# A six-bank PSUM ring that also serves the small steps, and stacked reloads in two halves of the heads

## What was changed

The bank that served the small steps becomes the ring's sixth. Ten kinds of small step (nine per unit and one per sequence) now take the ring's next bank when they come, and the context's projections at the start use psF. The reload of KS and QS goes in twelve transfers, first the six for heads 0 to 7, then the six for heads 8 to 15, with a semaphore for each half; `max` step 0 waits for the first half and `max` step 16 for the second. In every stacked reload, that of the cross-attention's keys and queries too, each row is cut into two pieces.

```diff
-RING = 5
+RING = 6
-MISC_READ = {
-    "tail_flip": ("on_done", lambda x, i: x.nth()),
...
-}
 RING_READ = {
...
+    "tail_flip": (1, "on_done", lambda x, i, n: x.nth()),
+    "tail_back": (1, "ont_done", lambda x, i, n: x.nth()),
+    "tail_project": (1, "resid_done", lambda x, i, n: x.nth()),
+    "tail_turn": (1, "x1T_done", lambda x, i, n: x.nth()),
+    "tail_query": (1, "qc_full", lambda x, i, n: x.nth()),
+    "join_flip": (1, "jon_done", lambda x, i, n: x.nth()),
+    "join_back": (1, "jont_done", lambda x, i, n: x.nth()),
+    "join_project": (1, "jresid_done", lambda x, i, n: x.nth()),
+    "gate_flip": (1, "x2T_done", lambda x, i, n: x.nth()),
+    "prep_turn": (1, "xpT_done", lambda x, i, n: x.batch(1, 1)),
...
-        psF, psO, misc = bank[RING:]
+        psF, psO = bank[RING:]
...
-            def load_plain(dst, rows, done):
-                for other in range(PARTS):
-                    r = other * PARTS * HD
-                    sp.dma_start(dst[r:r + PARTS * HD, :, :].rearrange("p h n -> p (h n)"),
-                                 rows.rearrange("a (d h) n -> (a d) (h n)", h=H)).then_inc(s[done], 16)
+            def halves(rows):
+                return rows.rearrange("p (c n) -> p c n", c=2)
+            def of_heads(rows, c, many):
+                return rows.rearrange("a (d c h) n -> a d c (h n)", c=H // many, h=many)[:, :, c].rearrange("a d x -> (a d) x")
+            def load_rows(dst, rows, at_row, done, c=0, many=H):
+                sp.dma_start(halves(dst[at_row:at_row + PARTS * HD, c * many:(c + 1) * many, :].rearrange("p h n -> p (h n)")),
+                             halves(of_heads(rows, c, many))).then_inc(s[done], 16)
...
-                        for part in range(PARTS):
-                            sp.wait_ge(s[f"k_saved{part}"], x.batch(16, 16))
-                            load_part(KS, part, k_d, "kq_moved")
-                        sp.wait_ge(s["q_saved"], x.batch(PARTS * 16, PARTS * 16))
-                        load_plain(QS, q_d, "kq_moved")
+                        for c in range(2):
+                            for part in range(PARTS):
+                                if c == 0:
+                                    sp.wait_ge(s[f"k_saved{part}"], x.batch(16, 16))
+                                load_rows(KS, k_d[part], part * PARTS * HD, f"kq_moved{c}", c, H // 2)
+                            if c == 0:
+                                sp.wait_ge(s["q_saved"], x.batch(PARTS * 16, PARTS * 16))
+                            for other in range(PARTS):
+                                load_rows(QS, q_d, other * PARTS * HD, f"kq_moved{c}", c, H // 2)
...
-                        load_plain(query_memory(x)[0], qc_d, "qc_moved")
+                        for other in range(PARTS):
+                            load_rows(query_memory(x)[0], qc_d, other * PARTS * HD, "qc_moved")
...
-                        if i == 0:
-                            te.wait_ge(s["kq_moved"], x.batch(NLOAD * 16, NLOAD * 16))
+                        if i % HT == 0:
+                            te.wait_ge(s[f"kq_moved{i // HT}"], x.batch(NLOAD * 16, NLOAD * 16))
...
                         te.wait_ge(s["x1_done"], x.nth())
+                        dst = bank_in_turn(place, name, x, i)
                         for t in range(T):
-                            last = turn(misc[:, t * P:(t + 1) * P], x1[:, x.par, t, :], ident[:, :])
+                            last = turn(dst[:, t * P:(t + 1) * P], x1[:, x.par, t, :], ident[:, :])
```

More of the change, by code:

```diff
@@ L444, in decoder_program @@
             ctx_turned ctxT_ok kc_proj kc_full kc_hi kc_rest kc_mid kc_low kc_saved kc_moved vc_proj vc_done
-            xp_done prep_turned xpT_done kq_proj kqv_taken kq_hi kq_rest kq_mid kq_low q_saved k_saved0 k_saved1 k_saved2 kq_moved v_proj
+            xp_done prep_turned xpT_done kq_proj kqv_taken kq_hi kq_rest kq_mid kq_low q_saved k_saved0 k_saved1 k_saved2 kq_moved0 kq_moved1 v_proj
             scores maxed max_split max_turned mrow_done mrow_moved0 mrow_moved1 scoresT exped value_done
@@ L518, in save_thrice @@
                 return sp.dma_start(dst.rearrange("a p n -> p a n"), parts.unsqueeze(1).to_broadcast([P, PARTS, parts.shape[-1]]))
[L520 to L524, removed]
             def number(u):
@@ L549, in walk @@
                     elif name == "prep_project":
-                        ge(sp, "kq_moved", x.batch(NLOAD * 16))
+                        for c in range(2):
+                            ge(sp, f"kq_moved{c}", x.batch(NLOAD * 16))
                         for part, ready in enumerate(("kq_hi", "kq_mid", "kq_low")):
@@ L571, in walk @@
                             for part in range(PARTS):
-                                load_part(KcS, part, kc_d, "kc_moved")
+                                load_rows(KcS, kc_d[part], part * PARTS * HD, "kc_moved")
                     elif name == "turn_max":
@@ L606, in context @@
                 for b in range(B):
-                    last = turn(misc[:, b * NCTX:(b + 1) * NCTX], ctx_sb[:, b, :], ident[0:NCTX, 0:NCTX])
+                    last = turn(psF[:, b * NCTX:(b + 1) * NCTX], ctx_sb[:, b, :], ident[0:NCTX, 0:NCTX])
                 last.then_inc(s["ctx_turned"], 1)
                 te.wait_ge(s["ctxT_ok"], 1)
-                mm(misc[:, 0:B * NCTX], wsq[:, CK, :], ctxT, start=True, stop=True).then_inc(s["kc_proj"], 1)
+                mm(psF[:, 0:B * NCTX], wsq[:, CK, :], ctxT, start=True, stop=True).then_inc(s["kc_proj"], 1)
                 for b in range(B):
@@ L617, in walk @@
             def walk(steps, before):
-                misc_last = next((step for step in reversed(before) if step[0] in MISC_READ), None) if before else None
                 held = ring_held(steps, before)
@@ L631, in walk @@
                 for name, x, i, place in in_turn(steps, before):
[L632 to L639, removed]
                     if name == "prep_turn":
                         te.wait_ge(s["xp_done"], x.batch(1, 1))
+                        dst = bank_in_turn(place, name, x, i)
                         for t in range(KC):
-                            last = turn(misc[:, t * P:(t + 1) * P], xp[:, t, :], ident[:, :])
+                            last = turn(dst[:, t * P:(t + 1) * P], xp[:, t, :], ident[:, :])
                         last.then_inc(s["prep_turned"], 1)
@@ L657, in walk @@
                             context()
-                            misc_last = "context"
                     elif name == "max":
                         g, j, t = i // 8, i % 8 // 2, i % 2
-                        if i == 0:
-                            te.wait_ge(s["kq_moved"], x.batch(NLOAD * 16, NLOAD * 16))
+                        if i % HT == 0:
+                            te.wait_ge(s[f"kq_moved{i // HT}"], x.batch(NLOAD * 16, NLOAD * 16))
                         q0 = x.par * U + t * P
@@ L703, in walk @@
                                 c, q = (t * 2 + half) * P, half * U + t * P
-                                last = turn(misc[:, c:c + P], OT[:, k, q:q + P], ident[:, :])
+                                last = turn(dst[:, c:c + P], OT[:, k, q:q + P], ident[:, :])
                         last.then_inc(s[done], 1)
@@ L708, in walk @@
                         te.wait_ge(s[ready], x.nth())
+                        dst = bank_in_turn(place, name, x, i)
                         for t in range(T):
-                            last = turn(misc[:, t * P:(t + 1) * P], On[:, k, t, :], ident[:, :])
+                            last = turn(dst[:, t * P:(t + 1) * P], On[:, k, t, :], ident[:, :])
                         last.then_inc(s[done], 1)
@@ L715, in walk @@
                         te.wait_ge(s[ready], x.nth())
+                        dst = bank_in_turn(place, name, x, i)
                         for t in range(T):
-                            last = mm(misc[:, t * P:(t + 1) * P], OnT[:, k, t * P:(t + 1) * P], wsq[:, w, :], start=True, stop=True)
+                            last = mm(dst[:, t * P:(t + 1) * P], OnT[:, k, t * P:(t + 1) * P], wsq[:, w, :], start=True, stop=True)
                         last.then_inc(s[done], 1)
@@ L725, in walk @@
                         te.wait_ge(s["x1T_done"], x.nth())
-                        mm(misc[:, 0:U], wsq[:, CQ, :], x1T[:, :], start=True, stop=True).then_inc(s["qc_proj"], 1)
+                        mm(bank_in_turn(place, name, x, i)[:, 0:U], wsq[:, CQ, :], x1T[:, :], start=True, stop=True).then_inc(s["qc_proj"], 1)
                     elif name == "tail_scores":
@@ L757, in walk @@
                         te.wait_ge(s["x2_done"], x.nth())
+                        dst = bank_in_turn(place, name, x, i)
                         for t in range(T):
-                            last = turn(misc[:, t * P:(t + 1) * P], x2[:, x.par, t, :], ident[:, :])
+                            last = turn(dst[:, t * P:(t + 1) * P], x2[:, x.par, t, :], ident[:, :])
                         last.then_inc(s["gate_flipped"], 1)
@@ L819, in context @@
```

(22 more changed lines are left out.)

## What the kernel has to compute

```python
x = x + pe[:, :S, :]
q = (x @ wq + bq).reshape(B, S, H, Hd).transpose(0, 2, 1, 3)   # k, v alike
scores = jnp.einsum('bhqd,bhkd->bhqk', q, k) / math.sqrt(Hd)
out = jnp.einsum('bhqk,bhkd->bhqd', jax.nn.softmax(scores, axis=-1), v)
h = out.transpose(0, 2, 1, 3).reshape(B, S, D) @ wo + bo + x
attn = layernorm(h) * gamma + beta
x = layernorm(x + attn)

scores = jnp.einsum('bhsd,bhnd->bhsn', Q, K) / SCALE           # K, V from the 77 context rows
topk_scores, topk_indices = jax.lax.top_k(scores, 32)
weights = jax.nn.softmax(topk_scores, axis=-1)
x = layernorm(x + gathered_values(weights, V) @ Wo.T + bo)

topv, topi = jax.lax.top_k(jax.nn.softmax(xt @ wg), 2)
for e in range(E):
    out = out + comb[:, e:e+1] * ((jax.nn.silu(xt @ w1[e]) * (xt @ w3[e])) @ w2[e])
x = layernorm(x + out)
```

## Baseline

| | |
|---|---|
| median of three runs | 912.53 us (911.18 to 915.34) |
| the profiled execution | 911.37 us, its span 909.2 us |
| TensorE (PE) busy | 726.8 us (80%) |
| VectorE (DVE) busy | 689.4 us (76%) |
| ScalarE (ACT) busy | 470.8 us (52%) |
| GpSimd (POOL) busy | 313.0 us (34%) |
| chain that ended last, by engine | DVE 43%, PE 28%, DMA 11%, issue 7%, ACT 5%, POOL 4% |

### Its profile

One profiled execution on the slowest core, in us unless ns is written; L12 is line 12 of the kernel. 1 busy time (PEld: TensorE's weight loads), 2 busy tenths in 40 slices (PEclk: granted clock), 3 DMA queues, 4 the chain that ended last, 5 costly groups with the idle time before them and its releaser, 6 DMA issues.

```text
span 909.2 us, 15407 instructions
## 1 busy us (share of the span) xinstructions
PE 726.8 (80%) x4590; PEld 498.7 (55%) x4590; DVE 689.4 (76%) x3925; ACT 470.8 (52%) x922; POOL 313.0 (34%) x302
## 2 busy tenths in 40 slices
PE   3399623578889787998799787998798789799796
PEld 2034312334667366754577365755566466678685
DVE  4477099789977999679976999689967996995200
ACT  3046622338444864468345854477355845655643
POOL 6000224012432336332433345341432344533453
PEclk9569756669989999999989999999899999989999
DMA  5600173400010007100010017000010001000000
GB/s 174 140 2 3 41 301 105 110 2 7 1 36 2 7 25 182 33 4 12 1 35 1 9 47 172 20 14 1 2 35 1 8 1 36 1 7 0 6 1 6
DMA packets 23725, 36.25 MB, mean 40 GB/s; under 512 B 2399, under 2 KB 21779, under 8 KB 22035
## 3 DMA queue, kind: packets, MB, share of 16 engines
q1 hardware_dynamic: 22923, 28.98, 12.5%
q10 hardware_dynamic: 720, 6.30, 1.7%
HBM read 25.45 MB, written 9.62 MB: 39 GB/s over the span
## 4 chain that ended last, share of the span: by engine, by line
DVE 43%; PE 28%; DMA 11%; issue 7%; ACT 5%; POOL 4%; SPq 1%; DVEq 0%; POOLq 0%; ACTq 0%
DVE Sc L1166 18%; PE bank L788 10%; DVE top_next L1171 9%; DMA QS<-parts_q 6%; PE bank L664 4%; PE bank L794 4%; DVE top_first_sb L1151 4%; DVE nmax L1111 3%; PE bank L680 2%; DMA pool_mem<-parts_qc 1%; DMA parts_k<-kq_p 1%; PE bank L694 1%; DVE yT L1082 1%; PE bank L736 1%; DVE Ec L1178 1%
## 5 line engine op out<-in xcount | busy, mean ns | idle before, releaser
L1043 POOL TENSOR_TENSOR hh<-xe_mem 128x512 f32<-128x512 f32 x128 | 164.8, 1288 | 286.1 <-ACT xe_mem L809 263.1
L1111 DVE TENSOR_REDUCE nmax<-bank 128x1 f32<-128x512 f32 x256 | 165.7, 683 | 70.9 <-PE bank L664 69.9
L1166 DVE MATCH_REPLACE8 Sc<-top_next,Sc 128x77 f32<-128x77 f32 x768 | 161.0, 223 | 0.0
L809 ACT ACTIVATE xe_mem<-bank 128x512 f32<-128x512 f32 x128 | 76.3, 596 | 145.2 <-PE bank L788 145.2
L794 PE MATMUL bank<-hh,w_sb 128*128 128x256 f32 x512 | 136.9, 391 | 10.5 <-POOL hh L1043 10.5
L788 PE MATMUL bank<-x2T,w_sb 128*128 128x256 f32 x512 | 139.7, 397 | 1.4 <-ACT xeT L809 1.4
L788 PE MATMUL bank<-xeT,w_sb 128*128 128x256 f32 x512 | 138.7, 395 | 0.0
L664 PE MATMUL bank<-KS,QS 96*128 96x512 bf16 x256 | 104.0, 432 | 34.8 <-DMA QS<-parts_q 24.9
L861 ACT ACTIVATE pool_mem<-bank 128x512 f32<-128x512 f32 x192 | 106.4, 634 | 29.3 <-PE bank L680 28.8
L1171 DVE MAX8 top_next<-Sc 128x8 f32<-128x77 f32 x768 | 116.2, 224 | 0.0
L794 PEld LDWEIGHTS bank<-hh,w_sb 128*128 128x128 f32 x512 | 96.8, 195 | 32.1 <-POOL hh L1043 15.4
(11 more groups left out here) (135 smaller groups left out, 930.5 us busy)
## 6 DMA issues: line engine op xcount, KB each, us to landing
w_sb<-in_w ACTq DMA_DIRECT2D x3, 2048.0 KB, 13.4
parts_k<-kq_p SPq DMA_DIRECT2D x12, 384.0 KB, 2.7
KS<-parts_k SPq DMA_DIRECT2D x12, 384.0 KB
QS<-parts_q SPq DMA_DIRECT2D x12, 384.0 KB
pool_mem<-parts_qc SPq DMA_DIRECT2D x21, 192.0 KB
parts_q<-kq_p SPq DMA_DIRECT2D x12, 128.0 KB, 1.8
parts_qc<-qc_p SPq DMA_DIRECT2D x24, 64.0 KB, 1.5
pool_mem<-in_x SPq DMA_DIRECT2D x4, 256.0 KB, 3.0
```

The costliest lines, as they stand in the source:

```text
L809: return nc.scalar.activation(out, in_, ACT.Identity, **more)
L1043: tt(hh[:, i % 2, :], sg[:, i % 2, :], h3s[:, i % 2, :], ALU.mult).then_inc(s["hidden_done"], 1)
L1111: v.tensor_reduce(nmax[:, g, j, t:t + 1], ring[place % RING][:, :], AX.X, ALU.max, negate=True).then_inc(s["maxed"], 1)
L1166: v.match_replace(tile, top, tile, TAKEN).then_inc(s["select_step"], 1)
```

## On the chip

New time over old: 0.9847, so faster.

The changed kernel took 899.3 us (median; 896.41 to 901.14) against 912.7 us before (911.18 to 915.34). The ratio is 0.9847 with a 95% interval of 0.9812 to 0.9883: 1.53% of 912.7, some 14.0 us, are gone. The profiled execution has a span of 897.6 us against 909.2.

A forecast was written before the change was run, and what follows sets the result against it. Bound by nearly full VectorE and TensorE in the loop and by TensorE's wait for stacked keys and queries at the start; 6.8 + 4 + 1 + 2 = 13.8 us off 912.5, about 898.5 us, range 887 to 908.

The forecast's parts named there:

- The first reload: At the start: the first sixteen row maxima need only the half that comes first, about 6.8 us less.
- The later reloads: Three later batches, where TensorE waits 8.5 us for stacked keys and queries: 4 us taken, as VectorE is busy there.
- The first cross-attention queries: First reload of the cross-attention queries, a TensorE wait of 5.5 us: may give 1 us.
- The sixth bank: Where TensorE waits for ring banks, at most 9.2 us for maxima and 8.0 for exponentials: 2 us net.
- The way to the slower side: In every unit, small steps hold ring banks, TensorE stops feeding ScalarE: 20 us lost, about 920 us; chance of slower 0.05.

## Review

### Why the prediction came out: the sum held, three of its terms did not

The time, 899.3 us, lies near the 898.5 forecast (912.5 less the forecast's sum of 13.8 is 898.7). Two causes made it, each shown by a run of its own: the earlier start on the first half of the heads (9.0 us with the new reloads alone, 904.15 us beside 913.8) and the sixth bank (6.7 us with the ring alone, 907.12 us). Together that is 15.7, beside the 14.0 measured for the whole change; the intervals, 7.0 to 10.8, 4.3 to 9.0 and 10.7 to 17.2, allow for the difference. The prediction had their sizes wrong in opposite directions: 11.8 us for the transfers and 2 for the ring. That the sum came so near is in part luck.

- **The first reload: right.** The forecast took 6.8 us, half of a transfer of 13.58, and the second half for free. The maxima began 7.4 us earlier (28.15 us against 35.54), and among the changed kernel's waits none for the second half is listed, at the start or later. With the changed kernel made to await both halves before the first maxima of every sequence it took 904.3 us, and with both awaited in all sequences but the first 897.8 us: the two differ in the first reload's early start alone.
- **The later reloads: the step failed.** The forecast gave 4 us of the 8.5 us that TensorE stood there, 6.57 of them in the second reload. None of it shows in the time: with the halves kept for the first sequence alone and both awaited in the others, the kernel took 897.8 us, no more than with the change in full (899.3). In the changed kernel VectorE was busy 55.35 us of the 57 around the second reload (from 104 to 161 us), and TensorE, no longer held by the transfer, stood 4.83 us at the next step for weights that VectorE was still masking. The forecast's reason, that a full VectorE wastes TensorE's earlier start in part, was right; it wasted all that can be measured.
- **The first cross-attention queries: the step failed.** 1 us was expected of the 5.5 us that TensorE waits for them; the wait is 5.7. The only thing that changed in that transfer is that each row goes in two pieces, and that did not speed up the stacks either: the DMA share in the second reload stayed at 0.74, and with both halves awaited everywhere the maxima began at 36.91 us, against 35.54 before.
- **The sixth bank: right in direction, mis-sized.** 2 us were expected, 6.7 measured (4.3 to 9.0). The forecast took the 17.2 us of TensorE's waits for banks held by maxima and exponentials as the ceiling, which held, and then discounted them too far, as "the reader's own pace" and for the places that the small steps take. With the old reloads and five banks shared by all steps the kernel took 913.7 us beside 914.28 for the kernel before, so those places cost nothing that shows and the gain is the depth. With four banks and the small steps in a bank of their own it took 928.67. Beside the kernel before, one bank less is 14.2 us slower and one more, shared, 6.7 faster. One bank less makes the experts' products, which ScalarE reads, wait for row maxima that VectorE has not yet read (9.6 us, a wait that is not among those listed with five). This fits a ring that lets ScalarE's work run on while VectorE is behind; for the sixth bank itself the list of waits does not show it.
- **The way to the slower side: not taken.** By the strongest rival, small steps that hold ring banks were to cost 20 us. With five banks shared by all steps the ratio to the kernel before was 0.9986 (0.997 to 1.0002): the sharing cost nothing that shows here.

Open: in which stretch the sixth bank is won. With the old reloads and six banks up to the fourth unit's self-attention, five later, the gain was 6.1 us; with five first and six later 6.5. So both stretches contribute, but the two add up to more than the 6.7 of six throughout, and the profiles differ from one another by several microseconds in a stretch, part of it by TensorE's clock (below).

### What to carry to other kernels

A wait for memory is worth removing where nothing else holds the engine next: at the start 7.4 us came back, while in the loop a wait of 6.6 us became one of 4.8 us for VectorE one step later. Before counting such a wait, look at what the following instruction on the same engine waits for, and whether the engine behind it is full. When a buffer is kept for small steps only, try it as one more place of the common ring: here that gave 6.7 us. Whether depth matters is found by taking one place away, a change of one or two lines (14.2 us slower here), and not from the waits alone: with the sixth bank those for the two readers fell by 6.2 us, but others grew by 4.5.

### What was not expected of the hardware

TensorE's clock in the first 110 us differs between executions whose instructions begin alike. Two kernels with the same six-bank ring run the same steps from the first maxima (36.49 and 36.91 us) to the first selection: one has the old reloads, the other the reloads in halves, but awaits both halves before the first maxima. Stretch, length, busy us (PE, PEld, DVE, ACT, POOL), clock, DMA share, GB/s; with the old reloads:

```profile
36.49:110.89 74.40, 59.30 (x482) 28.24 (x486) 45.97 (x98) 39.61 (x82) 6.09 (x10) 0.87 0.10 27
```

With both halves awaited:

```profile
36.91:113.70 76.79, 64.87 (x482) 29.70 (x486) 46.07 (x99) 39.72 (x82) 6.09 (x10) 0.77 0.11 27
```

The same number of matmul records, 482, cost 5.6 us more of TensorE at the lower mean clock, and the stretch is 2.4 us longer. In the kernel before TensorE worked from 52 to 56 us without a pause at 0.50 (1.2 GHz) and at 1.00 (2.4 GHz) from 60 to 64 us:

```profile
52.00:56.00 4.00, 4.00 (x14) 1.64 (x14) 3.81 (x7) 2.35 (x5) 0.00 (x0) 0.50 0.00 0
56.00:60.00 4.00, 4.00 (x28) 1.51 (x27) 1.39 (x5) 2.06 (x5) 0.00 (x0) 0.51 0.03 6
60.00:64.00 4.00, 4.00 (x37) 2.10 (x36) 2.45 (x4) 3.50 (x8) 0.00 (x0) 1.00 0.01 3
```

A difference of two microseconds between two single profiles in this stretch is therefore no evidence for a cause; the verdicts above rest on the repeated runs.
